# GpSimd's row sends in an attention and expert block: ahead of the deviations, in other slots, and eight of them after the attention

**Profile.** One profiled execution on the slowest core, in us unless ns is written; L12 is line 12 of the kernel. 1 busy time (PEld: TensorE's weight loads), 2 busy tenths in 40 slices (PEclk: granted clock), 3 DMA queues, 4 the chain that ended last, 5 costly groups with the idle time before them and its releaser, 6 DMA issues.

```text
span 955.1 us, 15523 instructions
## 1 busy us (share of the span) xinstructions
PE 726.4 (76%) x4816; PEld 475.0 (50%) x4816; DVE 509.0 (53%) x1976; ACT 401.8 (42%) x883; POOL 506.9 (53%) x514
## 2 busy tenths in 40 slices
PE   5679999999999899999997875002999898887200
PEld 3335556456455455565564534002888677776100
DVE  3076659669678578689678773600222222221038
ACT  3236656466556455556554441000444343433100
POOL 5000011157366366375565667773788888887720
PEclk9879999899899899998999985555999999999555
DMA  8684897457367456454354689104999999899877
GB/s 310 172 315 154 305 353 250 147 167 256 145 204 243 142 194 205 139 174 145 126 187 144 186 246 263 30 4 143 220 289 264 263 198 168 156 165 191 201 235 321
DMA packets 165262, 191.47 MB, mean 200 GB/s; under 512 B 21753, under 2 KB 146709, under 8 KB 165180
## 3 DMA queue, kind: packets, MB, share of 16 engines
q1 hardware_dynamic: 128764, 134.14, 44.2%
q0 software_dynamic: 30720, 38.03, 19.6%
q10 hardware_dynamic: 5696, 18.30, 5.0%
HBM read 100.64 MB, written 110.67 MB: 221 GB/s over the span
## 4 chain that ended last, share of the span: by engine, by line
PE 39%; DVE 22%; POOL 13%; DMA 11%; issue 10%; ACT 3%; ACTq 1%; POOLq 0%; DVEq 0%; SPq 0%
DMA acc_d<-ys,xg 9%; POOL acc_d L737 7%; DVE junk L1297 5%; PE stageA L990 5%; POOL slots_d L661 4%; PE outT L1066 4%; PE stageA L1006 4%; PE scores L1024 4%; PE scoresT L1046 3%; PE scoresT L1240 3%; PE scoresT L1050 3%; PE stageC L1125 2%; PE stageC L1107 2%; PE turns L1076 1%; DVE cmp L1395 1%
## 5 line engine op out<-in xcount | busy, mean ns | idle before, releaser
L661 POOL DMA_INDIRECT slots_d<-H,dest x256 | 257.5, 1006 | 183.1 <-PE outT L1066 55.5
L1297 DVE CUSTOM_DVE_ANT_0 junk<-scores,mask 128x256 bf16<-128x256 f32 x512 | 187.9, 421 | 81.5 <-PE scores L1024 79.3
L737 POOL DMA_INDIRECT acc_d<-ys,xg x128 | 198.0, 1547 | 60.4 <-issue 30.8
L798 ACT ACTIVATE PT<-scoresT 128x512 f32<-128x512 f32 (+1 forms) x320 | 153.5, 512 | 83.5 <-PE scoresT L1050 81.5
L1240 PE MATMUL scoresT<-xgT,wgu 128*128 128x256 f32 x512 | 127.0, 392 | 22.7 <-ACT xgT L903 22.5
L1240 PEld LDWEIGHTS scoresT<-xgT,wgu 128*128 128x128 f32 x512 | 95.8, 193 | 47.4 <-ACT xgT L903 34.3
L1046 PE MATMUL scoresT<-mask,identb 128*128 128x512 bf16 (+1 forms) x320 | 111.5, 349 | 8.4 <-ACT PT L798 5.1
L1024 PE MATMUL scores<-Ks,Qs 96*128 96x256 bf16 x512 | 102.8, 284 | 15.7 <-DVE mrowmax L1297 15.1
L1050 PE MATMUL scoresT<-Qs,Ks 98*128 98x256 bf16 (+1 forms) x640 | 112.0, 257 | 0.0
L1066 PE MATMUL outT<-PT,Va 128*32 128x256 f32 (+1 forms) x1280 | 91.4, 358 | 0.0
L1050 PEld LDWEIGHTS scoresT<-Qs,Ks 98*128 98x128 bf16 x640 | 64.5, 101 | 39.1 <-issue 9.1
(11 more groups left out here) (225 smaller groups left out, 1120.6 us busy)
## 6 DMA issues: line engine op xcount, KB each, us to landing
xg<-slots_d SPq DMA_DIRECT2D x64, 324.0 KB, 4.3
slots_d<-blank ACTq DMA_DIRECT2D x26, 648.0 KB, 5.6
parts_d<-parts SPq DMA_DIRECT2D x32, 384.0 KB, 3.1
Qs<-parts_d SPq DMA_DIRECT2D x96, 128.0 KB
Ks<-parts_d SPq DMA_DIRECT2D x90, 128.0 KB
acc_d<-zero SPq DMA_DIRECT2D x32, 272.0 KB
wgu<-L_ffn_w_gate_dram SPq DMA_DIRECT2D x64, 128.0 KB, 3.3
wgu<-L_ffn_w_up_dram SPq DMA_DIRECT2D x64, 128.0 KB, 3.3
```

The costliest lines, as they stand in the source:

```text
L661: pool.indirect_dma_start(out=slots_d[:, :], in_=H2[bt.par][:, t, :], in_offset=None, out_offset=bass.IndirectOffsetOnAxis(ap=dest[bt.par] ...
L737: pool.indirect_dma_start(out=acc_d[ACC[e]][:, :], in_=ys[e % NY][:, h, :], in_offset=None, out_offset=bass.IndirectOffsetOnAxis(ap=xg[e % ...
L798: sc_.activation(PT[m % NPT][:, :, 0:w], src, ACT.Exp).then_inc(sems["exp"], 1)
L1297: ins = v.tensor_tensor_reduce(out=junk[:, i, :], in0=bS[n % 2][:, i * 2 * P:(i + 1) * 2 * P], in1=mask[:, edge, :], scale=1.0, scalar=TAK ...
```

**Starting point.**

- median of 3 runs: 954.76 us (952.66 to 959.36)
- the profiled execution: 956.87 us, span 955.1 us
- TensorE busy, 250 to 320 us: 64.39 of 70 us
- TensorE busy, 530 to 560 us: 26.02 of 30 us
- TensorE busy, 600 to 620 us: 1.02 of 20 us
- GpSimd busy, 600 to 620 us: 15.43 of 20 us
- DMA share, 680 to 955 us: 0.96
- sends (L661): 256, 257.5 us busy, 1006 ns mean
- last send begins: 655.51 us
- first expert's rows loaded (3.12 us) from: 657.71 us

**Computes.**

```python
h = _layernorm(x, axis=-1) * (1 + ca) + sa
x = x + ga * _L0_attn_ref(h, ...)             # 16 heads, |i - j| <= 64
h = _layernorm(x, axis=-1) * (1 + cb) + sb
x = x + gb * _L0_ffn_ref(h, ...)
# inside the ffn, over all 4096 rows, E=64, K=8, CAP=256:
e = topk_idx.reshape(-1)
pos = jnp.take_along_axis(jnp.cumsum(oh, 0) - 1, e[:, None], 1)[:, 0]
buf = jnp.zeros((E, CAP + 1, h), x.dtype).at[e, pos_c].set(x[token])[:, :CAP]
g = jnp.einsum('ech,ehi->eci', buf, w_gate)
u = jnp.einsum('ech,ehi->eci', buf, w_up)
y = jnp.einsum('eci,eih->ech', jax.nn.silu(g) * u, w_down)
out = jnp.zeros((n, h), jnp.float32).at[token].add(y_slots * w_slot[:, None])
```

**Modification.** In each slot GpSimd issues its sends before its deviations. The twelve slots with two sends are others: of 3, 4, 5, 7, 9, 10, 12, 13, 14, 16, 18, 19 they become 1, 2, 4, 7, 8, 10, 12, 13, 14, 16, 17, 18. Batch 5 (B - 3), which had two sends in each of the first twelve slots and one in each of the last eight, now has one in each slot and two in slots 1, 4, 8 and 12 of the last batch; the eight that remain are issued after the attention, ahead of those of batch 6, by a loop that was there before and had nothing to do.

```diff
-TWO_SENDS = (3, 4, 5, 7, 9, 10, 12, 13, 14, 16, 18, 19)
+TWO_SENDS = (1, 2, 4, 7, 8, 10, 12, 13, 14, 16, 17, 18)
 SENDS = {slot: 1 + (slot % SLOTS in TWO_SENDS) for slot in range(20, 40)}
 assert sum(SENDS.values()) == T * K
 SENDS_OF = [SENDS] * B
-SENDS_OF[B - 3] = {slot: 2 if slot < 32 else 1 for slot in range(20, 40)}
+SENDS_OF[B - 3] = {slot: 1 + (slot in (21, 24, 28, 32)) for slot in range(20, 40)}
 SENDS_OF[B - 2] = {}
 SENDS_OF[B - 1] = {}
...
             def body(prev, now, nxt):
                 for slot in range(SLOTS):
                     g, u = divmod(slot, U)
+                    for bt, rows in sends(now, slot):
+                        send_some(bt, rows, now, slot)
                     for bt, _ in steps("a_rstd", now, slot):
                         a_rstd(bt)
                     for bt, half in behind("c_rstd", now, slot):
                         c_rstd(bt, half)
-                    for bt, rows in sends(now, slot):
-                        send_some(bt, rows, now, slot)
```

**After the run.** About level: a run takes 0.31% more time than it did.

| | median | lowest to highest |
|---|---|---|
| before | 954.97 us | 949.94 to 959.36 |
| changed | 957.52 us | 949.85 to 965.77 |

Each median is of 32 executions. The ratio is 1.0031, with a 95% interval of 1.0018 to 1.0044: slower by 0.3%, about 3.0 us (1.7 to 4.2). Executions that count as slow are not in the ratios: two of the changed kernel (965.55 and 965.77 us) and, in the last experiment, one of the kernel before (1471.52 us). The profiled execution of the changed kernel took 962.48 us, one of its longer ones.

The account below looks back on a forecast made before the run. The prediction took TensorE to bound the kernel up to 565 us, then GpSimd's chain of 64 sends. It summed 954.8 + 5.0 - 0.5 - about 0.3 = 959.0 us, between 952.5 and 965.0 us.

Parts of the forecast that it names:

- that term: GpSimd between attention and batch 6's sends: eight sends can't be hidden, so that chain starts 5.0 us later.
- the 3.28 us which GpSimd had idled before: GpSimd's wait for the next batch's destinations after the attention: takes up part of the eight sends, leaving 5.0 us.
- the turned order: Sends ahead of deviations in each slot: does little, perhaps giving back 0.5 us in the last batch.
- 0.5 us in the last batch: Gain the turned order may give back in the last batch of attention, taken off the forecast.
- about 0.3 us elsewhere: A further reduction of about 0.3 us in the forecast sum, with no place named for it.
- The two other ways: Alternative outcomes: a faster kernel at 950.5 us, or GpSimd's late start doubled, at 966 us.
- 966 us: End time if GpSimd's late start is doubled through the last batch's routing.
- The way to a faster kernel: Thinner sends in slots 3 to 5, none bunched in the last batch: some 1.5 us saved per batch, ending at 950.5 us.

Follow-up runs that it names:

- the last experiment: The changed kernel with sixteen sends of batch 5 behind the attention, one in each of slots 4 to 19: 967.31 us against 954.17 us before, ratio 1.0163.

**Why the prediction was right.**

The forecast was slower by 4.2 us, within 1% (959.0 us); measured were 957.52 us against 954.97 us before, and by the ratio 0.31% (0.18 to 0.44%). A send is here one indirect DMA of 128 rows, which GpSimd issues; it needs the destinations that VectorE writes at the end of a batch's routing.

**The main cause.** The kernel became slower because eight of batch 5's sends, which used to be out before the attention ended, now stand on GpSimd between the last slot of the attention and the sends of batch 6. Slot 19's send may not begin before slot 18's exponentials have ended (563.67 us in the changed kernel's trace); it and the eight behind it take 11.7 us, so batch 6's first send begins 5.96 us after its destinations are ready, against 0.76 us before. From there 64 sends run one behind the other with only the last deviations between them, and the experts wait for the last. That last send comes 91.4 us after the destinations instead of 86.4 us: 4.9 us on the path (91.35 less 86.42). With this part of the change alone the kernel took 957.84 us against 954.26 us, a ratio of 1.0042 (1.0015 to 1.0069), with the same 91.4 us. With this part alone undone the stretch was 86.4 us again, and the kernel took 953.61 us. With sixteen sends behind instead of eight the stretch was 101.7 us and the kernel 1.6% slower than before (1.0133 to 1.0194).

**The size of that term.** The prediction had 5.0 us: nine sends from 563.4 us end at 574.9 us, less the 569.85 us at which batch 6's first send began before. The traces have a shift of 5.2 us in the first send and 4.9 us in the last, each counted from the destinations. The small difference between the two lies in the last batch's deviations, which took GpSimd 4.1 us before and 3.8 us after.

**That the 3.28 us which GpSimd had idled before would take up part of the eight.** Right, and it is why there is no cost in proportion. In the changed kernel slot 19's send leaves GpSimd free for the next at 565.22 us, and batch 6's first could have begun at 570.5 us: room for four sends of 1.28 us. With four sends behind, the first send of batch 6 began 0.84 us after its destinations, as good as before. With eight behind but all the others let go by slot 15 it was 0.85 us. It takes more than about four sends behind slot 19's to be felt.

**That the turned order gives little.** The prediction took off 0.5 us in the last batch and about 0.3 us elsewhere. The 0.5 us did not show on the path. ScalarE's wait for the last batch's second half of deviations fell from 2.15 us to 1.71 us, but only with the order and the thinner sends together (2.16 us with either alone), and it did not bring the destinations forward: from batch 5's first send to batch 6's destinations it was 50.30 us in the changed kernel and 50.33 us with batch 5's spreading alone, at a granted clock of 0.94 in both. The gain is in the full batches, where the prediction saw little. In those that ran at full clock, from one batch's first send to the next one's, the old order took 65.03 and 65.20 us (one trace, with batch 5's spreading alone changed), the new order with the new slots 64.85 to 64.88 and 65.06 to 65.09 us (three traces, those with the spreading undone, with four sends behind, and with eight behind and none held): about 0.14 us each, for five full batches an estimated 0.7 us. So the prediction's 0.8 us came out right as a sum and wrong in its parts, which is luck. The prediction had the second half's deviations within 0.6 us of where they were. They came 0.49 us closer to the first half's (3.74 us behind them instead of 4.23 us), because now one send stands between the halves and not two. No time resolves such differences: with only the order and the slots changed the ratio is 0.9999 (0.9967 to 1.0031).

**The two other ways.** The prediction gave 966 us, should GpSimd's late start count twice because the last batch's routing slides as well. It did not. Batch 7's destinations slid from 612.3 to 617.9 us, but GpSimd was still busy with batch 6's sends until 621.2 us, so the routing was waited for no more than before. The way to a faster kernel, 1.5 us in each of six batches through thinner sends, did not come either; the full batches gave about a tenth of it. By their own numbers the two ends are 950.8 us (954.8 + 5 - 9), not 950.5 us, and 964.8 us (954.8 + 10), not 966 us; neither enters the forecast.

**What is left open.** 4.9 less 0.7 is 4.2 us, as forecast, but at the upper end of the 1.7 to 4.2 us that were measured; the medians are only 2.55 us apart. Where the rest of the 4.2 us went is not shown. From the last send to the end both kernels took 299.6 us in their traces, so it was not the expert stage there. With the spreading undone, the last batch's stretch from its first send to batch 6's destinations was 52.0 us against 50.2 us before, with TensorE at half clock (0.50) over the last 4 us and before only over the last 2 us (0.51); one trace can't tell whether the order does that or chance. Whether the change also alters how often the clock drops, which is worth more than the rest of the order's effect, these runs don't show.

**What to carry to other kernels.**

Where one engine works through a serial chain on which the next stage waits, count what its program order puts ahead of the chain, and see which semaphore holds each piece: leftover work is free only as far as the engine would have idled before the chain could start. Here four leftover sends fitted into the gap and eight did not, and letting go of the ones in the slots earlier made room for all eight. A change whose price is 5 us in runs that scatter by 5 us is best read as a distance between two events in one trace, and confirmed by making it larger: with sixteen sends behind, the distance grew by 15.3 us and the time by 1.6%.

**What the runs showed of the hardware.**

**TensorE's clock drops at the same place in some executions and not in others.** At the end of a batch TensorE waits for VectorE's maxima and is busy only 2.19 us of the stretch ahead of the next batch's first send. In the changed kernel's trace the batch that begins at 249.37 us goes on at a granted clock of 1.00 (2.4 GHz) after such a stretch; the one at 314.46 us, after one as good as equal, at 0.50 (1.2 GHz) until some 6.7 us later. The stretches of that trace (us, busy and count of TensorE, its weight loads, VectorE, ScalarE, GpSimd, then the clock, the DMA share and GB/s):

```profile
246.00:249.37 3.37, 2.19 (x20) 1.06 (x21) 3.30 (x19) 1.31 (x3) 0.00 (x1) 1.00 0.00 0
249.37:252.00 2.63, 2.63 (x21) 1.61 (x22) 2.28 (x14) 1.34 (x3) 2.02 (x3) 1.00 0.58 195
...
311.00:314.46 3.46, 2.19 (x20) 1.06 (x21) 3.39 (x20) 1.30 (x3) 0.00 (x1) 0.98 0.00 0
314.46:317.00 2.54, 2.54 (x11) 1.67 (x11) 1.34 (x8) 1.00 (x3) 1.94 (x2) 0.50 0.55 183
317.00:320.00 3.00, 3.00 (x12) 1.37 (x12) 1.74 (x8) 0.34 (x1) 1.65 (x2) 0.50 1.02 374
320.00:323.00 3.00, 3.00 (x17) 0.89 (x15) 0.00 (x0) 1.61 (x3) 0.29 (x1) 0.81 0.54 200
```

The second of these batches takes 68.7 us; in the trace with batch 5's spreading undone the same batch ran at full clock throughout and took 65.5 us. The kernel before dropped at its 249.72 us, where the changed one did not:

```profile
249.72:252.00 2.28, 2.28 (x11) 1.68 (x11) 1.34 (x8) 0.75 (x2) 1.94 (x2) 0.50 0.48 159
```

Such a drop at the end of a batch cost 3.2 us here; one that fell at 230 us, inside a batch, in the trace with sixteen sends behind, cost 0.5 us (65.35 us against 64.86 us). Their number differs from trace to trace. The changed kernel's trace had two more of the first kind than the one with four sends behind, and its batch 6's destinations came 6.3 us later (569.7 against 563.4 us). That executions scatter for the same reason is likely, but not shown. The Trainium skill, "TensorE: Matmul & The Clock Gate", section "Part 1: The HAM clock gate (the "warmup" mystery)", says that one kernel's cold stretch at its start comes out differently from run to run. These traces show the like in mid-kernel.

**A scatter's issue has a price that adds up.** One indirect DMA of 128 rows held GpSimd 0.97 us, and in a row they came 1.28 us apart, 64 of them for over 80 us, with the DMA engines nearly idle for much of it (a share of 0.05 from 600 to 620 us in the changed kernel). The Trainium skill, "DMA: Bandwidth & Descriptors", section "Anatomy of one DMA — SWDGE (gpsimd) path", calls the making of descriptors "small, variable". How much of the 0.97 us that is, the trace doesn't split; but for these scatters what GpSimd spends on each DMA is not small, since 64 of them in a row are what the experts wait for.
